# Row loads of the expert stage moved from GpSimd to the sync engine, and the second layer's weight split moved into the last two slots

## What was changed

The second layer's weights are split half at the end of slot 65 and half at the beginning of slot 66, and the loads of the first seven tiles are issued earlier in slot 66. In the expert stage the sync engine issues the row loads, six ahead of the tiles, then two and later one per tile, with eight buffers instead of four; GpSimd issues two rows' scatters first, four more around the last routing steps, and then the rest. The steps at which VectorE adds up the results are set by 0.86 per row and 4.0 instead of 0.82 and 3.5.

```diff
--- before.py
+++ after.py
@@ -105,7 +105,7 @@
 
 def weights_now(k):
 
-    return {UNITS - 1: [0], UNITS: [1], UNITS + 2: [2, 3]}.get(k, [])
+    return {UNITS - 1: [0], UNITS: [1]}.get(k, [])
 
 
 def scatter_now(k):
@@ -588,6 +588,12 @@
                     wait(sp, s["s_ps"], v, 1, 1)
                     wait(sp, s["q_ps"], u, 1, 1)
                     load_xc(sp, v.c, v.k + XC, [0])
+                if u.k == UNITS + 2:
+                    sp.wait_ge(s["s_ps"], UNITS)
+                    for q in range(RX):
+                        sp.wait_ge(sent[q], 32 * len(range(q, SIZES[0], RX)))
+                    for k in range(AHEAD):
+                        load_tile(sp, 0, k, k)
                 if late:
                     keep_base(sp, t)
                     keep_row(sp, t)
@@ -610,12 +616,6 @@
                     sp.wait_ge(s["s_ps"], UNITS - 1)
                     for e in range(E):
                         sp.dma_start(w2_in_s[:, e, :, :], w2[e].rearrange("(c p) n -> p c n", p=P)).then_inc(w2_in, 16)
-                if u.k == UNITS + 2:
-                    sp.wait_ge(s["s_ps"], UNITS)
-                    for q in range(RX):
-                        sp.wait_ge(sent[q], 32 * len(range(q, SIZES[0], RX)))
-                    for k in range(AHEAD):
-                        load_tile(sp, 0, k, k)
 
             over_slots(sp, slot)
 
@@ -803,6 +803,8 @@
 
             def slot(act, u, front, mid, back, end, late):
                 v, w, z = u.before(), u.before(2), u.before(3)
+                if u.k == UNITS + 2:
+                    weights_high(act, 3)
                 if front:
                     mean_out(act, u)
                 if back:
@@ -826,6 +828,8 @@
                     u_out(act, u)
                 if late:
                     route_turned(act, u.k - 4, FB)
+                if u.k == UNITS + 1:
+                    weights_high(act, 2)
                 if end:
                     hidden(act, z)
                 if late:
@@ -1229,14 +1233,22 @@
                     mean_stats(dve, u)
                     stats(dve, u, [3, 4])
                     mean_norm(dve, u)
-                if late:
+                last = u.k == UNITS + 2
+                if late and not last:
                     route_stats(dve, u.k - 4)
                 if mid:
                     unmask(dve, v)
                 if end:
                     token_norm(dve, z)
+                if late and last:
+                    route_stats(dve, u.k - 4)
                 if late:
                     route_norm(dve, u.k - 4)
+                if u.k == UNITS + 1:
+                    weights_low(dve, 2)
+                if last:
+                    experts_of(dve, 1)
+                    weights_low(dve, 3)
                 if front:
                     stats(dve, u, [5])
                 if mid:
@@ -1256,7 +1268,8 @@
                 if end:
                     token_out(dve, z)
                 for g, part in pieces_now(u.k):
-                    route_piece(dve, g, part)
+                    if part < 7 or u.k < UNITS + 1:
+                        route_piece(dve, g, part)
                 for k in weights_now(u.k):
                     weights_low(dve, k)
 
@@ -1300,7 +1313,7 @@
 
         N = TILES_ALL
         BEFORE = [sum(TILES[:g]) for g in GROUPS]
-        RF, RX2, YS = 8, 4, 5
+        RF, RX2, YS = 8, 8, 5
         xrow2 = [sb(f"xrow2_{i}", [P, C]) for i in range(RX2)]
         b2_rep = sb("b2_rep", [P, E, C])
         xT = [sb(f"xT{i}", [P, 2, CC, WIDE], F16) for i in range(3)]
@@ -1337,7 +1350,7 @@
 
         ready, final_step = [0.0], {}
         for t in range(T_ALL):
-            ready.append(max(ready[-1] + 0.82, BEFORE[group_of(t)] + TILES[group_of(t)] + 3.5))
+            ready.append(max(ready[-1] + 0.86, BEFORE[group_of(t)] + TILES[group_of(t)] + 4.0))
             if ready[-1] < N:
                 final_step[t] = int(ready[-1]) + 1
 
@@ -1347,6 +1360,14 @@
 
         LATE = range(len(final_step), T_ALL)
         rest = range(SIZES[0], T_ALL)
+        ring = (xrow2, xrow2_in, sent2, SIZES[0])
+
+        def rows_at(k):
+
+            n, held_up = 6 + 2 * min(k, 6) + max(k - 6, 0), rest.index(FIRST[-1]) + RX2
+            if n >= held_up:
+                return rest[held_up + k - 26:][:1] if k >= 26 else []
+            return rest[n:n + (2 if k < 6 else 1)]
 
         def piece_at(k):
             return k // 2 - 4 if k % 2 == 0 and 0 <= k // 2 - 4 < 8 else None
@@ -1382,10 +1403,14 @@
                 dst = out[:, 0, :] if t == UNITS else out[t // HALVES, 1 + t % HALVES * P:1 + (t % HALVES + 1) * P, :]
                 sp.dma_start(dst, fin[t % RF][0:rows_of(t), :]).then_inc(out_done[t % RF], 16)
 
+            for t in rest[:6]:
+                load_row(sp, t, *ring)
             sp.dma_start(b2_rep[:, :, :], b2.partition_broadcast(P)).then_inc(b2_in, 16)
             for k in range(N + 1):
                 if k + AHEAD < N:
                     load_x(sp, k + AHEAD)
+                for t in rows_at(k):
+                    load_row(sp, t, *ring)
                 if 0 <= k - 1 < N:
                     store_y(sp, k - 1)
                 if k in (3, 5):
@@ -1421,16 +1446,15 @@
                     pool.indirect_dma_start(y[q][0:n, :], None, ys_dram[g],
                                             bass.IndirectOffsetOnAxis(ap=slot_u[k][0:n, t:t + 1], axis=0)).then_inc(ga_in[q], 16)
 
-            for t in (UNITS - 1, UNITS):
+            scatter(pool, rest[0], *ring)
+            scatter(pool, rest[1], *ring)
+            for n, t in enumerate((UNITS - 1, UNITS)):
                 route_scale(pool, t)
+                scatter(pool, rest[2 + 2 * n], *ring)
                 route_base(pool, t)
-            ring = (xrow2, xrow2_in, sent2, SIZES[0])
-            for t in rest[:RX2 - 1]:
-                load_row(pool, t, *ring)
-            for t in rest:
+                scatter(pool, rest[3 + 2 * n], *ring)
+            for t in rest[6:]:
                 scatter(pool, t, *ring)
-                if t + RX2 - 1 in rest:
-                    load_row(pool, t + RX2 - 1, *ring)
             for t in range(T_ALL):
                 gather(pool, t)
 
```

## What the kernel has to compute

```python
logits = tokens.astype(jnp.float32) @ router_w.astype(jnp.float32).T
probs = jax.nn.softmax(logits, axis=-1)
rw, re = jax.lax.top_k(probs, TOP_K)
...
for e in range(E):
    h = jax.nn.gelu(tokens @ w1[e] + b1[e], approximate=False)
    y = h @ w2[e] + b2[e]
    out = out + combine[:, e:e + 1] * y
```

## Where the time went without the edit

| | before |
|---|---|
| time, median of 3 runs | 1547.72 us (1545.8 to 1554.57) |
| profiled execution, its own time | 1548.93 us |
| its span in the trace | 1547.0 us |
| mean granted TensorE clock | 0.955 |
| PE busy | 1362.6 us (88%) |
| VectorE, ScalarE, GpSimd busy | 1025.8, 812.2, 709.3 us |
| DMA moved | 423.68 MB, mean 274 GB/s |

### One profiled run, no edit

How to read it: one execution, slowest core, us unless ns; L and a number is a source line. 1 busy time by engine, 2 the same in 40 slices (tenths; PEclk the granted TensorE clock), 3 DMA queues, 4 the chain that set the end, 5 groups by cost and what they waited for, 6 DMA issues and landing times. The chain is left out here.

```text
span 1547.0 us, 61845 instructions
## 1 busy us (share of the span) xinstructions
PE 1362.6 (88%) x25169; PEld 1084.7 (70%) x25169; DVE 1025.8 (66%) x2724; ACT 812.2 (53%) x1999; POOL 709.3 (46%) x853
## 2 busy tenths in 40 slices
PE   4899999999999999999998999999859996888770
PEld 3677777777777777777676776777758894677550
DVE  5577677767677677878565665668656763677454
ACT  1555555655555556555454554555547663555330
POOL 2333433433434444334555555543314777451655
PEclk9999999999999999999999999999989998899785
DMA  8998988989988989888888988887245896687667
GB/s 283 409 309 293 311 299 282 319 281 299 307 293 290 302 292 298 296 273 289 300 302 285 310 306 287 311 302 246 71 164 197 272 297 207 219 278 231 213 214 220
DMA packets 186613, 423.68 MB, mean 274 GB/s; under 512 B 23968, under 2 KB 89312, under 8 KB 186208
## 3 DMA queue, kind: packets, MB, share of 16 engines
q1 hardware_dynamic: 170336, 380.27, 73.3%
q0 software_dynamic: 14048, 38.16, 7.8%
q10 hardware_dynamic: 1952, 1.32, 0.3%
HBM read 332.26 MB, written 87.39 MB: 271 GB/s over the span
## 5 line engine op out<-in xcount | busy, mean ns | idle before, releaser
L1124 DVE BATCH_NORM_STATS2 st<-xp 128x6 f32<-128x512 f32 x512 | 340.0, 696 | 17.2 <-DMA xp<-xpix 16.7
L652 POOL TENSOR_TENSOR rs_px<-px_ve,half_neg 128x16 f32<-128x16 f32 x64 | 187.0, 2921 | 163.8 <-DVE px_ve L1129 157.7
L1421 POOL DMA_INDIRECT y<-ys_dram,slot x130 | 125.8, 968 | 120.9 <-DVE fin L1584 50.4
L766 ACT ACTIVATE zT<-bank 128x512 f32<-128x512 f32 x256 | 138.8, 597 | 71.6 <-PE bank L969 71.6
L759 ACT ACTIVATE z_s<-bank 128x512 f32<-128x512 f32 x256 | 138.7, 598 | 64.1 <-PE bank L959 64.1
L928 PE MATMUL bank<-xc,u 128*32 128x64 f32 x8192 | 147.0, 220 | 21.2 <-issue 20.3
L928 PEld LDWEIGHTS bank<-xc,u 128*32 128x32 f32 x8192 | 129.1, 110 | 46.5 <-issue 38.5
L637 POOL TENSOR_TENSOR q_rs<-q_ve,half_neg 128x1 f32<-128x1 f32 x64 | 35.2, 550 | 266.0 <-DVE q_ve L1141 266.0
L969 PE MATMUL bank<-ident,z_s 128*128 128x128 f32 x1024 | 153.2, 283 | 2.1 <-issue 1.1
L740 ACT ACTIVATE u<-bank 128x512 f32<-128x512 f32 x256 | 132.2, 603 | 43.3 <-PE bank L907 43.3
L879 PE MATMUL bank<-xp,spread 128*32 128x256 f32 x2048 | 137.7, 386 | 16.5 <-DMA xp<-xpix 13.5
(11 more groups left out here) (179 smaller groups left out, 3149.1 us busy)
## 6 DMA issues: line engine op xcount, KB each, us to landing
xp<-xpix SPq DMA_DIRECT2D x256, 512.0 KB
xc<-xg SPq DMA_DIRECT2D x256, 512.0 KB
xc<-xs_dram SPq DMA_DIRECT2D x86, 256.0 KB
ys_dram<-y_s SPq DMA_DIRECT2D x86, 256.0 KB
xs_dram<-zero SPq DMA_DIRECT2D x57, 384.0 KB
base_dram<-h SPq DMA_DIRECT2D x65, 128.0 KB, 5.5
rows_dram<-tok SPq DMA_DIRECT2D x65, 128.0 KB, 5.3
hb<-base_dram SPq DMA_DIRECT2D x65, 128.0 KB
```

The source lines that it names most:

```text
L652: pool.tensor_tensor(rs_px[:, :], px_ve[:, :], half_neg[:, :], ALU.pow).then_inc(s["px_done"], 1)
L766: act.activation(zT[:, c, :, :].rearrange("p h (a r t) -> p r h a t", r=2, t=TS)[:, r, :, :, :], BIG[f][:, :].rearrange("p (a h t) -> p h ...
L1124: dve.bn_stats(st[:, j, :], xp[u.x][:, 2 * j:2 * j + 2, :].rearrange("p i c -> p c i")).then_inc(s["st_done"], 1)
L1421: pool.indirect_dma_start(y[q][0:n, :], None, ys_dram[g], bass.IndirectOffsetOnAxis(ap=slot_u[k][0:n, t:t + 1], axis=0)).then_inc(ga_in[q] ...
```

## Timing with the edit

New time over old: 1.023, so slower.

The changed kernel takes 1583.08 us (median of ten runs, 1577.09 to 1588.65) against 1547.27 us for the kernel before (median of ten): 1.023 times as long, 95% interval 1.0207 to 1.0252. Its profiled execution took 1585.75 us, with a span of 1583.9 us in the trace.

A forecast was written before the change was run, and what follows sets the result against it. TensorE was taken to set the expert stage's pace. 1548 us less 5 (weights) and 6 (first gathers) gave about 1537, plus 30 for two scatter runs starving TensorE: 1567 us, 8 times in 10 between 1530 and 1590.

The forecast's parts named there:

- TensorE sets the pace, and an unbroken run of about four or more indirect transfers starves it: Expert stage: TensorE busy 107.76 of 109 us; about four or more unbroken indirect transfers seem to starve it of instructions.
- Two runs, one early and one when the last group's slots are known: Expert stage: two unbroken scatter runs, some 12 rows (30 us) and 8 rows (20 us), costing about 25 and 15 us.
- The rule that the first 5 us are free and the rest is nearly lost: Unbroken runs in the expert stage: TensorE loses nearly all but the first 5 us, so about 25 and 15 us.
- The sync engine loads later rows only as tiles finish, which may halve the cost: Expert stage: later row loads break up the scatter runs and may halve their cost; 30 us went into the sum.
- What the change wins: 5 us from the weights and 6 us from the first gathers: Before the first transpose up to 4.91 us less; at the first gathers 16 transfers instead of 22, some 6 us.
- The other side: Rival: scatters alone do not starve TensorE, the 1294 us onset being chance of full DMA engines; 1537 us; faster outcome 0.35.

## Afterwards

### Why the prediction was right, and where it was off

The main cause: the change took out the row loads that had stood between every two scatters on GpSimd, and TensorE, which sets the pace of the expert stage, ran dry in the two long unbroken runs of scatters that this left (30 and 16 of them). TensorE's waits for nothing that the profile shows ("issue" in its rows) rose, ahead of the gathers, from 1.1 to 40.8 us, and the tiles fell 35.4 us behind in the first run and 15.5 us in the second. With nothing altered but a break of 1.33 us put after every two scatters, these waits fell to 0.2 us and the kernel took 1553.72 us; with one row load of the sync engine per tile besides, TensorE had no such wait left and the kernel took 1534.01 us, 0.9887 times the kernel before.

Step by step:

- *TensorE sets the pace, and an unbroken run of about four or more indirect transfers starves it.* This held for runs of six and more transfers, the shortest that show such waits; the number four was not tried. The forecast came from the kernel before, where TensorE began to stall while the last scatters, no longer divided by loads, were still going, before the first gather. Eight scatters at a time with breaks of 4.8 us, at the same mean rate, left 15.6 us of such waits where breaks of 1.33 us after every two left 0.2.
- *Two runs, one early and one when the last group's slots are known.* This held in place and order. The second was as forecast (16 transfers, 15.5 us against about 15). The first was longer: 30 transfers in 38 us where 24 in 30 us were forecast, and it cost 35.4 us, not 25. The rule that the first 5 us are free and the rest is nearly lost gives 33 and 15 us for the lengths that came, close to what they cost.
- *The sync engine loads later rows only as tiles finish, which may halve the cost.* This was counted too early, and it is the main term that was mis-sized: 30 us were put into the sum for two runs that were to cost 40, and they cost 50.9. The loads did break the first run, but only at 1215.0 us, when GpSimd came to stand 10.33 us for a row and TensorE was about to run freely again (from 1219.6 us). By the kernel's order 20 of the 34 row loads (six ahead, two in each of the first six steps, one in each of the next two) stand in the sync engine's queue ahead of the store of tile 6, which the stall held up until 1219.9 us, and exactly 20 rows were scattered by then. A short run of six scatters behind the second was not in the sum either; the tiles among which it falls lost another 3.9 us.
- *What the change wins: 5 us from the weights and 6 us from the first gathers.* The weights were over-counted: 4.91 us is the whole split, and half of it, 2.49 us, still stands before the first transposes, which came 1.8 us earlier. The weights' part alone brought 1546.8 against 1551.3 us, with an interval that just reaches no change. The gains later in the stage were under-counted: the first gathers cost 8.2 us less, tiles 6 to 20 won back 4.0 us and the rest of the stage 5.5 us. With the 1.1 us by which tile 4 was early, the gains come to 18.8 us where 11 were forecast. That is luck on the side of the number: with gains of 11 us the time would by this account have been about 1591 us, just outside the stated range.
- *The other side: scatters alone do not starve TensorE, and the full DMA engines did it.* This did not come. With a quarter of the tokens in each scatter, GpSimd's queue took 10.5% of the DMA engines in the stall, all queues together 34%, and TensorE still ran only 8 matmuls in 22 us. That excludes full DMA engines; the number of packets is taken up below.

What the runs do not show is the path by which GpSimd's issuing holds up TensorE. The DMA queues of the changed kernel, first from 1184 to 1216 us, in the stall, then from 1225 to 1257 us, behind it (packets, MB, share of the engines), are these:

```profile
q1 hardware_dynamic: 2439, 3.13, 32.2%
q0 software_dynamic: 1241, 3.41, 29.7%
```

```profile
q1 hardware_dynamic: 4401, 6.73, 64.4%
q0 software_dynamic: 288, 0.79, 7.0%
q8 instruction: 4, 0.07, 0.8%
q14 instruction: 2, 0.02, 0.2%
```

In the kernel before, from 1184 to 1216 us of its own trace, with TensorE busy almost throughout (107.76 of 109 us from 1181 to 1290 us), GpSimd's queue and the two behind it had

```profile
q0 software_dynamic: 1308, 3.56, 31.8%
q8 instruction: 3, 0.05, 0.6%
q14 instruction: 2, 0.02, 0.2%
```

So GpSimd's queue moved as many packets there as in the stall, for as large a share of the engines (part of them row loads), and TensorE was not starved: neither the number nor the share of its packets tells the two apart. The queues that carry instructions moved nothing in the stall and six packets in the same length of time behind it. That fits a fetch of instructions that is held up, but a TensorE that consumes little also asks for little, so it is not shown. The Trainium skill's page "Runtime: NRT & Kernel Launch", section "Instruction fetch mechanics", has each engine's instructions streamed in 16 KiB blocks by a DMA queue of its own, the cost of crossing a block "mostly hidden". The block size agrees with the page of the changed kernel's profile (205 packets, 3.36 MB on the larger of these queues, so 16.4 KB each); if it is the fetch that stalls here, it is not hidden. The Trainium skill's page "DMA: Bandwidth & Descriptors", section "Queues, rings and completion order", has each DMA engine take turns between its queues packet by packet. By that alone fewer packets of GpSimd should have let instructions through sooner; with 32 tokens per scatter there were 28 per us in place of 39, and the stall was the same.

A second cost was hidden behind the first. With the break of 1.33 us after every two scatters, the sync engine stood at row loads whose buffers were still in use, and the tile loads behind them came late: 25.5 us of such waits, and 16.0 us of TensorE waiting for tiles. In the changed kernel itself TensorE had no such wait from 1160 to 1310 us.

### What to carry to other kernels

Before taking "idle" or "cheap" instructions out from between indirect transfers on GpSimd, look in the trace for a stretch where such transfers already follow each other, and see what the other engines do some 5 us into it: that stretch forecast this outcome. In this kernel a break of about 0.9 us or more after every two indirect transfers kept TensorE supplied. And do not queue loads that wait for a buffer ahead of loads that the pacing engine needs.

### What the runs showed of the hardware

A scatter of 32 tokens took GpSimd 0.86 us, one of 128 tokens 0.96 us, and runs of either starved TensorE alike (40.5 and 40.8 us of "issue" waits). The break that was enough lies close to what a row load gave: 0.71 us after every two scatters left 8.4 us of "issue" waits, 0.88 us (the load before) 1.1 us, 1.33 us left 0.2 us. Starved, TensorE mostly issued one instruction, now and then two, every 0.7 us or a multiple of it (0.72, 1.41, 2.10 us), at 1.2 GHz after the clock had fallen. Its waits began 5.3 us into the unbroken run of the kernel before, and 6.0, 6.1 and 6.0 us into the two long runs of scatters and the first gathers of the changed kernel. The first of these began at 1177.34 us, and TensorE was still busy 5.29 of 6 us from 1178 to 1184 us, as the first of these two lines of the changed kernel's stretches shows, with the stall below it:

```profile
1178.00:1184.00 6.00, 5.29 (x49) 4.61 (x48) 1.89 (x3) 2.55 (x7) 4.48 (x6) 1.00 0.58 193
1184.00:1216.00 32.00, 5.87 (x18) 2.06 (x18) 1.98 (x3) 0.77 (x2) 23.68 (x25) 0.57 0.62 204
```
